# A 3x3 convolution on eight cores: output half 0 of the last unit mixed from two products, not accumulated from PSUM

## What was changed

In the last unit, ScalarE copies the first product, scaled, to a free plane of `prod`. VectorE subtracts that copy from the second product (scaled while it is read from PSUM), forms the sum as twice the copy plus the difference, and adds these two to the four rows, one step a row. The counts of `y_done` for the stores change with the number of steps. TensorE's last product, whose third group uses the first product's bank, waits for ScalarE's copy in place of VectorE's fourth step.

```diff
@@ sync: stores
-            sp.wait_ge(y_done, Y_B0 + 2 * TILE_ROWS)
+            sp.wait_ge(y_done, Y_B0 + TILE_ROWS)
             store(1, 0)
...
-                sp.wait_ge(y_done, Y_B0 + TILE_ROWS * (PRODS + g))
+                sp.wait_ge(y_done, Y_B0 + TILE_ROWS * (PRODS - 1 + g))
@@ scalar, after the loop over the units
+            act.wait_ge(y_done, Y_A1)
+            act.wait_ge(pe_done, PRODS * LAST + 1)
+            bank = bank_of(0, 0)
+            nc.scalar.activation(prod[:, 0, 0, :].rearrange("p (g n) -> p g n", g=NG), ps[:, bank:bank + 2, 0:G_COLS],
+                                 ACT.Identity, scale=evac_scale[:, PAIR_B[0]:PAIR_B[0] + 1]).then_inc(prod_ready, 1)
@@ vector
             dve.wait_ge(evac_ready, 1)
+            plus, minus, bank = prod[:, 0, 0, :], prod[:, 0, 1, :], bank_of(1, 0)
+            dve.wait_ge(prod_ready, PRODS * LAST + 1)
+            dve.wait_ge(pe_done, PRODS * LAST + 2)
+            dve.wait_ge(y_done, Y_B0)
+            mixes[0] += 1
+            nc.vector.scalar_tensor_tensor(out=minus.rearrange("p (g n) -> p g n", g=NG),
+                                           in0=ps[:, bank:bank + 2, 0:G_COLS],
+                                           scalar=evac_scale[:, PAIR_B[1]:PAIR_B[1] + 1],
+                                           in1=plus.rearrange("p (g n) -> p g n", g=NG),
+                                           op0=ALU.mult, op1=ALU.subtract).then_inc(mix_ready, 1)
+            dve.wait_ge(mix_ready, mixes[0])
+            mixes[0] += 1
+            nc.vector.scalar_tensor_tensor(out=plus, in0=plus, scalar=2.0, in1=minus, op0=ALU.mult,
+                                           op1=ALU.add).then_inc(mix_ready, 1)
+            for row, part, scalar in ((1, minus, -PB), (3, minus, -PB ** 3), (2, plus, PB ** 2), (0, plus, 1.0)):
+                if row == 2:
+                    dve.wait_ge(mix_ready, mixes[0])
+                y = out_rows(1, 0, row)
+                nc.vector.scalar_tensor_tensor(out=y, in0=plane(part), scalar=scalar, in1=y,
+                                               op0=ALU.mult, op1=ALU.add).then_inc(y_done, 1)
             for n, (k, co) in enumerate(LAST_PRODUCTS):
                 bank, at = bank_of(k, co), NJ + k * TILE_ROWS
+                if n < NC:
+                    continue
                 if n < PRODS - 1:
                     dve.wait_ge(pe_done, PRODS * LAST + n + 1)
...
-                        if row == 0 or n % 2:
-
-                            dve.wait_ge(y_done, Y_B0 + TILE_ROWS * (n - n % 2) + (row + 1 if n % 2 else 0))
...
-                        dve.wait_ge(y_done, Y_B0 + TILE_ROWS * n)
+                        dve.wait_ge(y_done, Y_B0 + 2 * TILE_ROWS)
@@ tensor
                     if last_product:
 
-                        pe.wait_ge(y_done, Y_B0 + TILE_ROWS)
+                        pe.wait_ge(prod_ready, PRODS * LAST + 1)
```

## The program it belongs to

```python
def ref(x, W0, lora_A, lora_B):              # x: 8 x 256 x 80 x 80, float32
    v = group_norm(x, groups=32, eps=1e-5)
    base = conv3x3(v, W0)                    # 256 -> 256 channels, padding 1
    low = conv3x3(v, lora_A)                 # rank 8
    delta = einsum('or,brhw->bohw', lora_B, low)
    return x + base + 2.0 * delta
```

## Baseline

| | |
|---|---|
| time, median of 3 runs | 196.83 us |
| the profiled execution's own time | 196.65 us |
| its span on the slowest core (core 3) | 194.9 us |
| spans of all cores | 192.8 to 194.9 us |
| PE busy | 170.6 us (88%) |
| DVE busy | 166.5 us (85%) |
| ACT busy | 79.3 us (41%) |
| chain that ended last, by engine | PE 37%, DVE 25%, issue 4%, ACT 2% |

### One profiled run, no edit

The page is one execution under the profiler, slowest core; times in us unless marked ns, Lnnn a source line. Parts: engine busy times, 40 slices in busy tenths (PEclk is TensorE's granted clock), DMA queues, the critical chain, the costliest instruction groups (busy, mean ns, idle before and its releaser), DMA issues.

```text
span 194.9 us, 2332 instructions; the slowest of 8 cores (192.8 to 194.9 us)
## 1 busy us (share of the span) xinstructions
PE 170.6 (88%) x934; PEld 96.5 (50%) x934; DVE 166.5 (85%) x203; ACT 79.3 (41%) x86; POOL 2.9 (1%) x36
## 2 busy tenths in 40 slices
PE   6894344999899799999999999999799999999940
PEld 4340123455355455555555555555455555555640
DVE  0036995999999899999999979999979993999993
ACT  3066465998798345535383180000870111000000
POOL 4000000000000000000000000000000000000000
PEclk9755555599999999999999999999999999999996
DMA  2999998000000000000000000000000000029947
GB/s 54 252 271 338 323 324 293 8 3 0 0 2 0 3 0 0 0 3 0 0 0 0 3 0 0 2 3 0 0 0 0 3 0 0 0 85 381 370 192 321
DMA packets 2938, 15.76 MB, mean 81 GB/s; under 512 B 344, under 2 KB 352, under 8 KB 2528
## 3 DMA queue, kind: packets, MB, share of 16 engines
q1 hardware_dynamic: 2928, 15.62, 23.5%
HBM read 9.07 MB, written 6.55 MB: 80 GB/s over the span
## 4 chain that ended last, share of the span: by engine, by line
PE 37%; DVE 25%; issue 4%; ACT 2%; DVEq 0%
PE ps L897 37%; DVE xs L842 6%; DVE xs L745 6%; DVE common L679 3%; DVE xs L850 2%; DVE prod L734 2%; DVE prod L730 2%; DVE u L715 2%; DVE xs L757 2%; DVE t_rows L705 1%; ACT u L421 1%; ACT prod L443 1%; DVE t_rows L702 1%; ACT prod L441 0%; DVE w_lo L651 0%
## 5 line engine op out<-in xcount | busy, mean ns | idle before, releaser
L897 PE MATMUL ps<-u,w_hi 128*128 128x395 f16 (+3 forms) x588 | 104.2, 333 | 3.3 <-ACT prod L443 1.1
L897 PEld LDWEIGHTS ps<-u,w_hi 128*128 128x128 f16 x588 | 57.3, 99 | 46.4 <-issue 2.3
L897 PE MATMUL ps<-u,w_lo 128*128 128x395 f16 (+3 forms) x294 | 53.4, 330 | 0.0
L897 PEld LDWEIGHTS ps<-u,w_lo 128*128 128x128 f16 x294 | 28.6, 98 | 20.4 <-DVE w_lo L651 0.4
L443 ACT ACTIVATE prod<-ps,bias,evac_scale 128x800 f32<-128x800 f32 x16 | 15.6, 1013 | 33.4 <-DVE xs L745 20.4
L715 DVE SCALAR_TENSOR_TENSOR u<-t_rows,row_scale,u 128x1600 f16<-128x1600 f32 (+1 forms) x14 | 22.7, 1642 | 3.5 <-ACT u L421 3.5
L679 DVE SCALAR_TENSOR_TENSOR common<-xs 128x1600 f32<-128x1600 f32 (+2 forms) x16 | 22.4, 1402 | 0.0
L421 ACT ACTIVATE u<-t_rows,row_scale 128x1600 f16<-128x1600 f32 (+1 forms) x12 | 18.0, 1514 | 8.2 <-DVE t_rows L705 5.5
L868 PE MATMUL ps<-w_hi 16*128 16x512 f32 (+1 forms) x20 | 14.2, 883 | 6.9 <-DVE w_full L523 5.8
L552 DVE BATCH_NORM_STATS2 stats<-xs 128x6 f32<-128x400 f32 x17 | 8.7, 563 | 12.8 <-DMA xs<-x_dram 12.8
L745 DVE SCALAR_TENSOR_TENSOR xs<-prod,xs 128x800 f32<-128x800 f32 x18 | 16.7, 983 | 0.0
(11 more groups left out here) (69 smaller groups left out, 84.9 us busy)
## 6 DMA issues: line engine op xcount, KB each, us to landing
xs<-x_dram SPq DMA_DIRECT2D x6, 800.0 KB, 16.2
out_dram<-xs SPq DMA_DIRECT2D x3, 1600.0 KB, 6.0
xs<-x_dram SPq DMA_DIRECT2D x4, 400.0 KB, 17.4
w_full<-w0t_dram SPq DMA_DIRECT2D x2, 768.0 KB, 17.1
out_dram<-xs SPq DMA_DIRECT2D x1, 800.0 KB, 3.5
w_full<-w0t_dram SPq DMA_DIRECT2D x2, 384.0 KB, 17.3
out_dram<-xs SPq DMA_DIRECT2D x1, 480.0 KB, 3.1
out_dram<-xs SPq DMA_DIRECT2D x1, 320.0 KB, 2.7
```

What stands on the lines that cost most here:

```text
L897: return nc.tensor.matmul(plane(ps[:, bank_of(k, co) + bank, 0:(t1 - t0) * W])[:, :, o0:o1], w[:, ci, UNITS[s][1][k], kw, co * P:(co + 1) ...
```

## Measured

Change in run time: -0.65%.

The changed kernel took 195.19 us (median of 4 runs, 194.76 to 195.58), beside 196.76 us for the kernel before (median of 4, 196.19 to 196.95). The ratio is 0.9935, 95% interval 0.9915 to 0.9954: 0.9 to 1.7 us less.

What follows compares the result with a forecast made beforehand. The prediction took VectorE to set the end in the last 20 us; half 0 would end 1.8 us earlier, but the third product lets 1.5 us count, so 196.83 goes to 195.3 us, range 194.9 to 196.1.

Steps and rivals of the forecast that it cites:

- VectorE's part, 1.5 us: Last unit: VectorE's third set of four steps starts near 181.26 us in place of 182.76, 1.5 us off the end.
- What bounds the kernel there: Last 20 us: VectorE sets the end, twelve PSUM steps without a gap from 174.90 us, third set 1.54 us behind its product.
- The gain is cut off by the third product: Output half 0 done near 180.9 us, was 182.7; third product done only at 181.22, so not all 1.8 us count.
- The durations: VectorE on output half 0: first mix about 1.05 us and waited for, second mix and four row steps 0.92 each.
- The copy on ScalarE costs nothing: Last unit: the 0.93 us copy can run at about 169.0 to 170.0 us, while VectorE is busy with the unit before.
- The final store has the same size and moves along: End of the kernel: the last store keeps its size and shifts earlier with the VectorE steps ahead of it.
- The slower end, a copy or mixes that come too late: Output half 0 ends past 182.7 us through a late ScalarE copy or the two dependent mixes; slower was given 0.03.
- The 197.4 us given for a copy delayed to 177.5: Example of the slower case: ScalarE's copy in the last unit delayed to 177.5 us gives about 197.4 us; thought unlikely.

## Review

### Why the prediction held in the time, and which of its terms was off

The main cause of the gain is that VectorE's work on the first two products of the last unit got shorter and ended about 1.8 us earlier. Of that, 1.5 us count: VectorE's third set of four steps started 1.54 us after its product, the third, before and 0.04 us after it with the change. Cutting two of the eight old steps to a fifth of their columns, with nothing of the change, let the twelve steps behind that set start 1.34 us earlier (1.50 with the change) and gave about the same ratio (0.9933 against 0.9935).

The two terms behind the forecast of 195.3 us are VectorE's part, 1.5 us, which was right, and the final stores, which were taken to cost what they did before and took 0.3 to 0.4 us more. Together they make 1.1 to 1.2 us less, not 1.5, so part of the agreement with the measured 195.19 us is luck.

- What bounds the kernel there: said to be VectorE, twelve steps on PSUM without a gap, the third set 1.54 us behind TensorE's product. Right.
- The gain is cut off by the third product: output half 0 was to be done 1.8 us earlier, but only 1.5 of it to count. Right, and the step that made the size: from the start of the convolution to the last twelve steps the kernel took 151.66 us before and 150.16 after, on all cores. With two of the four row steps of the changed kernel cut to a tenth, VectorE waited 1.74 us for the third product in place of 0.24 and nothing was gained there.
- The durations: the first mix was put at 1.05 us, the second and the four row steps at 0.92 each, so that half 0 would be done 5.8 us after the second product. Measured: 5.90 us, so the term was off by 0.1. The first mix started 0.21 us after the end of the product, not at once, and the step from SBUF took 0.90 us from start to start; both went into slack. The Trainium skill, "VectorE: DVE Perf Modes", section "The TRN2 errata", gives a VectorE step that reads PSUM a fixed cost of 120 cycles and one that reads SBUF 58; the difference makes an estimate of 0.065 us at its 0.96 GHz. The trace agrees, with 1043 ns for the one and 983 for the other.
- The copy on ScalarE costs nothing: right, it ran for 0.93 us long before it was needed. But it also saves little: done by VectorE itself it delayed the last steps by only 0.08 us (150.24 against 150.16), as VectorE has 0.58 us of idle time before the first mix and 0.24 before the third set.
- "The final store has the same size and moves along": this step failed. The stretch from the last twelve steps to the end grew from 8.27 to 8.59 us (8.65 in the second profile), since the last stores now come right behind the store of output half 0, with no gap between. With that store cut to a tenth in the changed kernel the stretch was 8.24 us and the ratio 0.9912; the same cut in the kernel before gave 1.0006. So 0.3 to 0.4 us of the 1.5 are given back, and the gain is 1.1 to 1.3 us (ratios 0.9945 and 0.9935 in two comparisons). The forecast of 195.3 us came very near the measured 195.19, and the medians of that comparison, 196.76 and 195.19, even differ by 1.57 us; but with four runs of each its interval, 0.9 to 1.7 us, doesn't tell 1.5 from 1.1. The changed kernel timed again on another chip took 195.42 us against 196.42; its interval, 0.8 to 1.3 us, leaves 1.5 out.
- The slower end, a copy or mixes that come too late, didn't occur: the copy was done at 169.45 us, 5 us before the second product. The 197.4 us given for a copy delayed to 177.5 fit one that is done at 177.5; for one that begins then, the forecast's own durations give about 198.2.

What stays open is what makes the last stores slower. On four of the eight cores of the changed kernel their last packets ended 5.3 to 5.4 us after the issue, where it was 4.9 to 5.0 before, and on two of these four the time behind the last packet grew as well; on two others the packets ended after 5.0 us, but the time behind the last packet was 1.3 and 1.4 us where it was 1.0 and 1.1; on the last two nothing changed. Whether the lengthening comes from the core's own queue or from the traffic of a neighbouring core was not told apart: core 3 of the changed kernel had its DMA engines busy for 0.88 of the half microsecond ahead of the last stores' issue and still took only 8.09 us, while core 0, with 0.31 of it, took 8.69. The Trainium skill, "HBM Reference", section "Specifications (TRN2)", says that two cores share the bandwidth of one memory, about 358 GB/s each when both stream; core 7 of the changed kernel moved 371 GB/s in the microsecond from 185 us, deep in the gapless stores, which is near that, and 416 GB/s in the one from 188 us, behind a short pause, which is above it, and no run left a single core storing. The Trainium skill, "DMA: Bandwidth & Descriptors", section "Latency and other measured facts", says that the confirmation of the write in memory is the largest part of a transfer's fixed time, and that a more lightly loaded memory makes that time smaller. The longer time behind the last packet on core 0, 1.4 us against 1.1, is in line with that; it doesn't show it.

### What to carry to other kernels

When one engine's work is shortened, look for the next time at which its input is there: the gain ends at that point, and an engine that already waits there can often take a further step back for nothing, so moving work off it earns little. Then follow the stores as well: where the compute before them shrinks, a gap between the stores can close, and part of the gain goes there. The windows of DMA activity just ahead of the last store show in advance how long that gap is: here it was about 1.5 us, no longer than the gain. And to size a small gain, count from a common event in the program on every core: here it was the same to 0.02 us on eight cores, while the times of whole runs of the same kernel scattered by up to 0.8 us.

### What the runs showed of the hardware

- Stores issued right behind another store took longer here: from the issue of the first of the last stores to the end of the span, the median of the eight cores was 5.98 us before, with the DMA engines idle for over 1 us ahead of it, and 6.30 and 6.37 in two profiles of the changed kernel, with hardly a gap; with the store ahead cut to a tenth it was 5.96. Single cores of the changed kernel lay between 5.8 and 6.6.
- A VectorE step behind a wait for TensorE started 0.04 us after the product's end when it was the only wait to come (the third set), and 0.21 us after it where another wait followed in the program (the first mix). Which part of the 0.17 us the wait behind it takes wasn't tried.
- VectorE steps on 800 columns of float32 overlap: one from SBUF lasts 983 ns and the next starts after (3.69 - 0.98) / 3 = 0.90 us; on PSUM one lasts 1043 ns and the next starts after (11.79 - 1.04) / 11 = 0.98 us.
